# A graph network of two layers on one core: the last round's index DMAs on 128 rows, two rounds gathered in the prelude, the last y stores released

**Trace summary.** One profiled execution on the slowest core, in us unless ns is written; L12 is line 12 of the kernel. 1 busy time (PEld: TensorE's weight loads), 2 busy tenths in 40 slices (PEclk: granted clock), 3 DMA queues, 4 the chain that ended last, 5 costly groups with the idle time before them and its releaser, 6 DMA issues.

```text
span 1529.2 us, 23466 instructions
## 1 busy us (share of the span) xinstructions
PE 1062.3 (69%) x5247; PEld 746.2 (49%) x5247; DVE 1101.3 (72%) x4641; ACT 868.1 (57%) x1686; POOL 836.9 (55%) x601
## 2 busy tenths in 40 slices
PE   3656776776656666637777777666666877997866
PEld 1235555665544444524444444444444765446765
DVE  6987777776556555538888888776753877778978
ACT  5956566656544544327666766655563545665533
POOL 6768888888888888657666667665652000000000
PEclk9989989889888978769999999998986998998989
DMA  9979889877666666557887778899986996306999
GB/s 278 386 250 225 218 216 216 192 163 159 146 146 146 145 145 143 120 137 188 194 197 192 194 193 201 238 259 257 265 231 198 354 326 229 136 27 235 407 403 372
DMA packets 231506, 333.62 MB, mean 218 GB/s; under 512 B 42106, under 2 KB 93394, under 8 KB 231444
## 3 DMA queue, kind: packets, MB, share of 16 engines
q1 hardware_dynamic: 157516, 285.22, 55.6%
q0 software_dynamic: 68864, 38.50, 20.3%
q10 hardware_dynamic: 5064, 9.29, 1.9%
HBM read 179.16 MB, written 153.71 MB: 218 GB/s over the span
## 4 chain that ended last, share of the span: by engine, by line
POOL 36%; DMA 26%; issue 15%; PE 12%; DVE 8%; SPq 1%; ACT 1%; DVEq 1%; POOLq 0%; ACTq 0%
POOL acc L808 20%; POOL acc L824 10%; DMA acc<-tabs,target_b 8%; DMA acc<-zT,target_b 8%; POOL xin L785 6%; PE ps L1494 6%; DMA zT<-x_dram 3%; DVE res L1088 2%; DMA xin<-acc 2%; PE ps L1504 2%; PE ps L1470 1%; PE ps L1473 1%; DVE zT L1342 1%; DVE zT L1346 1%; PE ps L1476 1%
## 5 line engine op out<-in xcount | busy, mean ns | idle before, releaser
L1390 PE MATMUL ps<-zT 128*128 128x512 f32 (+5 forms) x784 | 298.7, 536 | 206.7 <-ACT zT L924 133.2
L808 POOL DMA_INDIRECT acc<-zT,tabs x196 | 316.7, 1616 | 69.2 <-issue 58.5
L1390 PEld LDWEIGHTS ps<-zT 128*128 128x128 f32 (+1 forms) x784 | 172.7, 231 | 358.8 <-issue 197.4
L877 ACT ACTIVATE zT<-res,zT 128x128 f32<-128x128 f32 x398 | 158.5, 480 | 111.4 <-DVE zT L1167 111.4
L824 POOL DMA_INDIRECT acc<-zT,target_b x100 | 163.9, 1639 | 91.8 <-DMA acc<-tabs,target_b 30.5
L1125 DVE SCALAR_TENSOR_TENSOR zT<-zT 128x128 f32<-128x128 f32 (+3 forms) x392 | 193.2, 549 | 11.7 <-DMA zT<-row_dram 5.4
L824 POOL DMA_INDIRECT acc<-tabs,target_b x96 | 152.1, 1584 | 90.3 <-DMA acc<-tabs,target_b 31.2
L1193 DVE BATCH_NORM_STATS2 zT<-zT 128x6 f32<-128x128 f32 (+1 forms) x384 | 79.2, 279 | 164.8 <-DMA zT<-in_x_dram 164.5
L785 POOL DMA_INDIRECT xin<-in_x_dram,tabs x140 | 144.3, 1031 | 53.5 <-issue 42.1
L1382 PE MATMUL ps<-ident,zT 128*128 128x128 f32 (+1 forms) x784 | 118.4, 300 | 62.4 <-ACT zT L877 62.2
L1419 PE MATMUL ps<-wr,hT 128*128 128x128 f32 (+1 forms) x784 | 103.0, 286 | 53.2 <-DVE zT L1184 48.9
(11 more groups left out here) (148 smaller groups left out, 1959.7 us busy)
## 6 DMA issues: line engine op xcount, KB each, us to landing
acc<-bst SPq DMA_DIRECT2D x12, 2112.0 KB, 21.9
acc<-bst SPq DMA_DIRECT2D x48, 528.0 KB
zT<-row_dram SPq DMA_DIRECT2D x98, 256.0 KB, 5.6
zT<-in_x_dram SPq DMA_DIRECT2D x48, 512.0 KB, 6.8
zT<-acc SPq DMA_DIRECT2D x48, 512.0 KB, 4.3
x_dram<-res SPq DMA_DIRECT2D x48, 512.0 KB, 5.2
zT<-x_dram SPq DMA_DIRECT2D x42, 512.0 KB, 8.6
out_dram<-zT SPq DMA_DIRECT2D x42, 512.0 KB, 7.9
```

The lines of the kernel that those rows point to most:

```text
L808: pool.indirect_dma_start(acc1, bass.IndirectOffsetOnAxis(ap=target_a[0:p, k, j:j + 1], axis=0), v[0:p, j, :], None, compute_op=ALU.add).t ...
L877: ins = nc.scalar.activation(to[0:p, c, :], t[0:p, c, :], ACT.Identity, bias=nm[0:p, par, k:k + 1], scale=rs[0:p, par, k:k + 1])
L1390: ins = nc.tensor.matmul(psA[:, 0:j + 1, 0:p], t[0:p, j, :], same[0:p, par, at:at + j + 1, 0:p], start=(j == ROWS - 1), stop=(j == 0))
```

**Old kernel.**

| what | value |
|---|---|
| time, median of 3 runs | 1533.28 us (1531.57 to 1533.95) |
| the profiled execution's own time, and its span | 1530.96 us, 1529.2 us |
| busy: TensorE matmul, VectorE, ScalarE, GpSimd | 69%, 72%, 57%, 55% |
| chain that ended last: GpSimd, DMA, issue, TensorE, VectorE | 36%, 26%, 15%, 12%, 8% |
| chain, largest lines: scatters of the first sweep (L808), of the second (L824), gathers (L785) | 20%, 10%, 6% |
| mean of one scatter in L808 (196 of them), of one gather in L785 (140) | 1616 ns, 1031 ns |
| first and last scatter start of the first sweep, last of the second | 104.03, 658.88, 1156.93 us |

**Reference program.**

```python
edge_index = stack([src, dst])                       # 25000 edges, 50000 nodes, 128 columns, fp32
h = maximum(layernorm(x), 0)
summed = segment_sum(h[src], dst, 50000)             # gather by src, scatter-add by dst
deg = segment_sum(ones(25000), dst, 50000)
x = x + (summed / maximum(deg, 1)[:, None]) @ W_l.T + h @ W_r.T
h = maximum(layernorm(x), 0)
agg = segment_sum(edge_attr_128, src, 50000)         # scatter-add by src
h = bn(silu(concatenate([h, agg], axis=1) @ W1 + b1), g1, be1)
h = bn(silu(h @ W2 + b2), g2, be2)                   # mean and variance over all 50000 nodes
x = x + h @ W3 + b3
```

**Modification.** The tail's gathers and scatters take all 128 partitions instead of 106; the targets of the 22 added ones are spare rows behind the 50000 nodes (`dump`), set once by VectorE in the prelude, and GpSimd waits for that. Rounds 29 and 31 are gathered in the prelude instead of in rounds 25 to 28. The last two steps of SyncE's stores in the first sweep no longer wait for the scatters of their rounds, and the wait for all y stores stands behind the first loads of the second sweep instead of ahead of them.

```diff
-            def store_a(i, par, tail, late, slot):
-                sp.wait_ge(*this(s_sc1, par, i, 64))
+            def store_a(i, par, tail, late, slot, held=True):
+                if held:
+                    sp.wait_ge(*this(s_sc1, par, i, 64))
...
-            store_a(IT - 1, 1, False, 2, 0)
-            store_a(IT, 0, True, 2, 0)
+            store_a(IT - 1, 1, False, 2, 0, held=False)
+            store_a(IT, 0, True, 2, 0, held=False)
...
-            all_stored(A["stored"], KEPT)
             sp.wait_ge(*this(s_sc1, 0, IT, 64))
             sp.wait_ge(*this(s_sc1, 1, IT - 1, 64))
             sp.wait_ge(*this(A["transposed"], 0, IT))
...
             for par in range(2):
                 load_b_edges(1, par, False, 0)
+            all_stored(A["stored"], KEPT)
             sweep(sp, step_b, (KEPT,), wide=True, margin=2)
...
                     pool.indirect_dma_start(
-                        row_ring[0:p, k % RING, j, :], None, x,
-                        bass.IndirectOffsetOnAxis(ap=icol[0:p, c:c + 1], axis=0)).then_inc(s_ring[k % RING], 16)
+                        row_ring[:, k % RING, j, :], None, x,
+                        bass.IndirectOffsetOnAxis(ap=icol[:, c:c + 1], axis=0)).then_inc(s_ring[k % RING], 16)
...
-                        acc1, bass.IndirectOffsetOnAxis(ap=target_a[0:p, k, j:j + 1], axis=0),
-                        v[0:p, j, :], None, compute_op=ALU.add).then_inc(s_sc1[par], 16)
+                        acc1, bass.IndirectOffsetOnAxis(ap=target_a[:, k, j:j + 1], axis=0),
+                        v[:, j, :], None, compute_op=ALU.add).then_inc(s_sc1[par], 16)
...
-                        acc2, bass.IndirectOffsetOnAxis(ap=target_b[0:p, k, j:j + 1], axis=0),
-                        vrow_b[k % RING][0:p, j, :], None, compute_op=ALU.add)\
+                        acc2, bass.IndirectOffsetOnAxis(ap=target_b[:, k, j:j + 1], axis=0),
+                        vrow_b[k % RING][:, j, :], None, compute_op=ALU.add)\
...
-                return 0 <= k <= RF and (k % 2 == 0 or k >= 2 * PRE)
+                return 0 <= k <= RF and (k % 2 == 0 or k >= 2 * PRE + RING)
...
             for i in range(1, PRE):
                 gather_pre(i)
+            for k in range(2 * PRE + 1, 2 * PRE + RING, 2):
+                gather(k, 0, ROWS)
             pool.wait_ge(s_idx, 48)
+            pool.wait_ge(s_set, 5)
             pool.wait_ge(s_zero1, 16 * ZPARTS)
...
             dve.wait_ge(s_const, 7)
+            for target in (target_a, target_b):
+                nc.vector.tensor_copy(target[:, RF, :], dump[:, :])
```

More of the change, by code:

```diff
@@ L779, in gather @@
                 i, par = k // 2, k % 2
-                p = edge_parts(k == RF)
                 if lo == 0 and i - 2 >= (PRE if par else 0):
```

**Predicted.** The prediction took GpSimd's issuing of descriptor sets to bound the first sweep. Its terms, 8.1 + 2.4 + 5.5 + 2.9 + 5.0 = 23.9 us off 1533.3, gave 1509.4 us, 8 times in 10 between 1502 and 1518 us.

**After the run.** Change in run time: -1.7%.

The kernel after takes 1507.97 us (median of 4 runs, 1505.05 to 1510.06) beside 1533.53 us before (median of 4 as well): a ratio of 0.9834 with a 95% interval of 0.9816 to 0.9853, so 25.6 us less (22.5 to 28.2). The forecast was 1509.4 us, and the time lies in its range.

The account below looks back on a forecast made before the run.

Parts of the forecast that it names:

- The path: First sweep: GpSimd's issuing sets the chain of waits; eight gathers leaving rounds 25 to 28 take 10.2 us out, net -8.1 us.
- The prelude: Eight added gathers mostly fill GpSimd's 6.6 us wait for clearing acc1; first scatter near 106.1 instead of 104.03 us, 2.1 us back.
- The tail's gathers: Tail round: four gathers on 106 partitions take about 1.6 us each, against 0.97 us on 128: -2.4 us.
- The tail's scatters: Four per sweep, 2.7 us each in the first against 1.6 us full: -5.5 us there, -5.0 us in the second sweep.
- The three earlier starts: First sweep's tail: three scatter starts come earlier, giving 3.3 us of the 5.5 us.
- should land some 2.2 us sooner: First sweep's last tail scatter, 7.23 us from start to landing: landing some 2.2 us sooner, part of the -5.5 us.
- The y store behind the landing: Between the first sweep's last landing and the second sweep's first load: y store and its wait leave the path, -2.9 us.
- The stages between: The stages between and behind the shortened parts only shift, with no term of their own in the sum.

**Why the prediction was right, and which of its terms were off.**

The forecast was a sum of five terms, 23.9 us; 25.6 us were measured. The main cause of the outcome is the tail round's row count: with the padding to 128 rows alone the kernel took 1519.19 us beside 1534.74 us, ratio 0.9919 (0.9890 to 0.9948), 12.4 us by the ratio (8.0 to 16.9) and 15.6 us by the medians, of the 25.6. Both sweeps end in four scatter-adds that everything behind them waits for, and on 106 rows these four took 16.3 and 15.9 us from the first start to the last landing; on 128 rows they take 8.9 us. A scatter of 106 rows moves few of them at once (in a stretch with nothing else on the queue at most four, and its packets took 17.9% of the time of 16 engines), beside 742 packets of 8 B; one of 128 rows has up to 24 under way (95.0%), and no such small packets.

- **The path.** That GpSimd's issuing sets the pace of the first sweep held where the gathers left it. The eight gathers moved out of rounds 25 to 28 shortened such a round from 12.70 to 10.16 us; alone, this part of the change gave 7.2 us (4.0 to 10.3), where -8.1 us had been forecast. It does not hold to the very end of the sweep: rounds 46, 47 and the tail waited 2.54, 2.64 and 3.53 us for the scatters of the round before to land, which the forecast left out.
- **The prelude.** The forecast let the first scatter start 2.1 us later; it started 1.0 us later in the kernel after and 0.5 us with the gathers alone. The added gathers filled the former 6.6 us wait for the clearing whole, and ScalarE, for which GpSimd had waited 1.98 us ahead of the first scatter, was nearly ready. In the kernel after GpSimd was free at 104.50 us and waited 0.5 us for ScalarE, so not even the whole of the 1.0 us is GpSimd's.
- **The tail's gathers.** 1.6 us against 1.0 us each, -2.4 us, as forecast from the rows.
- **The tail's scatters: the mis-sized term.** Forecast were -5.5 us at the end of the first sweep and -5.0 us at the end of the second; measured from first start to last landing were -7.4 and -7.1 us. The three earlier starts gave 3.5 us, as forecast. The step that failed is that the last scatter "should land some 2.2 us sooner": it landed 3.9 us sooner (7.23 to 3.33 us) and 3.5 us sooner (6.77 to 3.31 us). The forecast gave no working for the 2.2 us. What it had not seen is that the landing of such a scatter is slow in itself: behind the end of the instruction it took 4.51 us on 106 rows and 1.78 us on 128. The trace before already held the sign of it, 2564 packets in 0.17 MB while three such scatters ran, and landings of full scatters to compare with. The 1.6 us of a full scatter, which the forecast cites beside the rows of the tail, stands in the page before (mean 1616 ns), not in those rows.
- **The y store behind the landing.** Forecast -2.9 us. The load of acc1 does start on the landing. But the release also let the last clearing of acc2 (528 KB) go while round 47's scatters were landing, so the tail waited 4.60 us instead of 3.53 us for its turn. With only the stores changed the kernel took 1532.11 us beside 1534.74 us, by the ratio 2.1 us less (4.6 less to 0.3 more), and the wait was 4.42 us. A collision started by an earlier store was not among the terms; the wait it adds is about 1 us, and with the clearing held again the ratio was 0.9829 beside 0.9834, so it can't be told apart in the time.
- **The stages between.** "Only shift" holds within what single executions spread: from the second scatter round of the second sweep to its tail the kernel after took 469.7 us, before 465.5 us, and the five kernels of the experiments 463.7 to 468.0 us. The kernel with the clearing held, all but the same program, had the 463.7, so the 4.2 us are not shown to be an effect of the change.

That the total came out so near is in part luck. With the terms as the traces show them (4.0 us more from the tail's scatters, 1.1 us more from the prelude, 1.1 us less for the longer wait) the forecast's 23.9 us would have been 27.9 us. In the profiled execution 3.4 us of the lead were gone by the second sweep's tail and 0.7 us more behind its landing, and no run shows why. The interval of the measured difference, 22.5 to 28.2 us, holds both sums.

The parts add up within their noise: the padding, the moved gathers and the released stores, each alone, gave 15.6, 7.5 and 2.6 us by medians, 25.7 us together, and 25.6 us in one. By ratio they are 12.4, 7.2 and 2.1 us, 21.7 us, with intervals of several us each. The data show neither a large overlap nor a large help of one part by another.

That a tail shorter than 128 rows is not slow as such was shown by one of 112 rows: 1507.17 us, ratio 0.9824, no slower than 128 rows, at 128 packets for each scatter. The Trainium skill (page "DMA: Bandwidth & Descriptors", section "Why a DMA increments its semaphore by 16 and not by 1") states that a DMA is spread over the largest number of engines, at most 16, that divides the size of its slowest dimension. By that rule it would be 16 engines for 128 and for 112 partitions and 2 for 106. The trace agrees: a gather of 128, 112 or 106 rows landed in 16 shares of eight rows, 16 of seven, or two of 53 (two times 6 x 8 + 5), and in such stretches at most four rows of a 106-row scatter were under way at once, against up to 24 with 128 rows. The section "Why small descriptors are slow (HBM only)" of the same page puts a fixed cost on every packet and every descriptor; the trace agrees in kind: a packet of 8 B took 8 ns on average and one of 512 B 83 ns, ten times as long for 64 times the data. Over 8.9 us of the tail, 0.17 MB in 2564 packets took 28.9% of the engines' time, and 0.26 MB in 576 packets 32.5%, which is 24 and 18 us of one engine's time for each 0.1 MB. How much of the slow tail is due to the small packets and how much to the two shares was not separated.

**What to carry to other kernels.**

Look at the row count of the last, ragged round of an index DMA: if it isn't a multiple of 16, try padding it to the next one and aim the added rows at spare memory. Here 106 rows were slow and 112 and 128 were not; other counts were not run. What it saves is both issue time and landing time, and it counts in full where a stage waits for that landing. The packets of the queue, divided by the DMAs in a stretch, show such a case before anything is changed. When a store or a clearing is released from a wait, look at what lands in the moment at which it now starts.

**What the runs showed of the hardware that was not expected.**

- A scatter-add of 106 rows of 512 B took 2.7 us to issue and 7.23 us to land; one of 112 or 128 rows took 1.5 us and 3.2 to 3.3 us. The instruction's own row shows only the issue: the landing comes 1.7 to 4.5 us after its end. The Trainium skill (page "Perfetto Trace Analysis", section "DMA Instruction — SWDGE (GPSIMD)") says the same of the profiled window of such a DMA, that it ends with the generation of descriptors; the trace agrees, 1.55 us in the row against 3.33 us in the chain.
- One scatter-add of 106 rows was 864 packets: 106 whole rows of 512 B, 742 = 14 x 53 packets of 8 B, and 16 of 4 B; at most four rows were under way at once in a stretch in which one such scatter ran alone. The mean size of 66 B alone suggests rows cut into pieces, and the sizes show that they are not.
- A gather suffers less from 106 rows than a scatter: 1.6 us against 1.0 us to issue. It makes 96 packets more than one of 128 rows (14 x 7 small ones, and 14 large in place of 16), where a scatter makes 720 more; with four gathers and eight scatters that is the 6144 by which the two runs differ.
- Eight more gathers of 64 KB in the prelude, at the fullest stretch of the DMA engines, delayed the first scatter by only 0.5 us in the kernel with nothing else changed, and by 1.0 us in the kernel after.
